# The first attention layer of a vision tower: projection in another order, convolution read from PSUM, f16 parts, keys folded into queries

**Profiler page.** One profiled execution on the slowest core, in us unless ns is written; L12 is line 12 of the kernel. 1 busy time (PEld: TensorE's weight loads), 2 busy tenths in 40 slices (PEclk: granted clock), 3 DMA queues, 4 the chain that ended last, 5 costly groups with the idle time before them and its releaser, 6 DMA issues.

```text
span 580.5 us, 11548 instructions
## 1 busy us (share of the span) xinstructions
PE 517.8 (89%) x4331; PEld 397.0 (68%) x4331; DVE 413.1 (71%) x880; ACT 306.7 (53%) x604; POOL 105.9 (18%) x91
## 2 busy tenths in 40 slices
PE   6898678399899999999999999999997994999765
PEld 4576357267677777777777777777774684977444
DVE  0538688836688777887787777777777778636777
ACT  1425775734455655556544554545544376573742
POOL 6927039030000000000000000000021696210000
PEclk9989988688999999999999999999998895568879
DMA  8702000010345354453543534435300000000001
GB/s 316 302 6 95 1 2 2 1 55 0 112 157 192 118 169 138 151 192 114 175 157 131 192 123 165 153 135 192 125 14 1 2 2 0 3 1 2 1 1 42
DMA packets 12608, 54.25 MB, mean 93 GB/s; under 512 B 2016, under 2 KB 2656, under 8 KB 12064
## 3 DMA queue, kind: packets, MB, share of 16 engines
q1 hardware_dynamic: 12576, 53.84, 27.0%
HBM read 53.08 MB, written 0.76 MB: 93 GB/s over the span
## 4 chain that ended last, share of the span: by engine, by line
PE 76%; DVE 14%; ACT 6%; issue 3%; DMA 1%; POOL 0%; SPq 0%; DVEq 0%; ACTq 0%
PE bank L719 33%; PE bank L738 17%; PE bank L577 3%; PE bank L558 2%; PE bank L809 2%; PE bank L826 2%; PE bank L697 2%; DVE arena L1743 2%; ACT arena L1110 2%; PE bank L934 1%; PE bank L537 1%; PE bank L863 1%; PE bank L912 1%; PE bank L852 1%; PE bank L529 1%
## 5 line engine op out<-in xcount | busy, mean ns | idle before, releaser
L719 PE MATMUL bank<-arena 128*128 128x296 f16 x1560 | 217.2, 289 | 0.0
L719 PEld LDWEIGHTS bank<-arena 128*128 128x128 f16 x1560 | 152.7, 98 | 43.7
L738 PE MATMUL bank<-arena 128*128 128x296 f16 x780 | 119.5, 289 | 3.3 <-DVE arena L1515 3.3
L1563 DVE TENSOR_TENSOR arena<-arena 128x296 f32<-128x296 f32 x128 | 61.6, 481 | 60.0 <-ACT arena L1133 57.3
L1133 ACT ACTIVATE arena<-bank 128x296 f32<-128x296 f32 x130 | 53.6, 412 | 86.5 <-PE bank L719 86.5
L738 PEld LDWEIGHTS bank<-arena 128*128 128x128 f16 x780 | 75.7, 98 | 26.6 <-DVE arena L1515 5.0
L1114 ACT ACTIVATE arena<-stage 128x768 f16<-128x768 f32 x64 | 53.7, 842 | 46.1 <-PE bank L738 46.1
L1511 DVE TENSOR_TENSOR arena<-arena,bank 128x296 f32<-128x296 f32 x130 | 60.0, 462 | 4.4
L494 POOL TENSOR_TENSOR wup<-l1w,wraw 128x1024 f16<-128x1024 f32 x3 | 6.4, 2126 | 308.2 <-ACT wraw L1167 308.2
L1515 DVE TENSOR_TENSOR arena<-arena 128x296 f16<-128x296 f32 x130 | 61.5, 473 | 0.3 <-ACT arena L1140 0.3
L1544 DVE TENSOR_TENSOR arena<-stage,arena 128x768 f16<-128x768 f32 x62 | 59.0, 951 | 0.0
(11 more groups left out here) (281 smaller groups left out, 788.0 us busy)
## 6 DMA issues: line engine op xcount, KB each, us to landing
stage<-w_experts SPq DMA_DIRECT2D x32, 768.0 KB, 5.6
arena<-mask_rows SPq DMA_DIRECT2D x31, 592.0 KB, 4.2
arena<-patches SPq DMA_DIRECT2D x3, 576.0 KB, 6.0
l1w<-l_w SPq DMA_DIRECT2D x1, 1536.0 KB, 15.3
wup<-w_up SPq DMA_DIRECT2D x1, 1024.0 KB, 8.8
wraw<-ffn_w SPq DMA_DIRECT2D x1, 1024.0 KB, 13.2
wup<-ffn_w SPq DMA_DIRECT2D x1, 1024.0 KB, 5.0
arena<-tok_w SPq DMA_DIRECT2D x3, 256.0 KB, 5.0
```

Of the source, the lines that this page charges most:

```text
L719: mm = pe.matmul(dst[:, 0:HT], w[:, slot, w_at], half(x, k, hf), start=n == 0, stop=n == 5)
L738: mm = pe.matmul(bank[2 * hf + m][:, 0:HT], w[:, slot, w_at], x[:, hf, :], start=False, stop=last and i == 2, skip_group_check=True)
L1563: d.tensor_tensor(gated[:, hf, :], sg[:, hf, :], mask_ring[:, j, hf * HT:(hf + 1) * HT], ALU.mult).then_inc(gated_done, 1)
```

**Timings so far.**

| what | value |
|---|---|
| time, median of 3 runs (lowest, highest) | 584.68 us (582.54, 598.59) |
| time of the profiled execution, its span | 582.18 us, 580.5 us |
| PE busy, share of the span | 517.8 us, 89% |
| DVE busy | 413.1 us, 71% |
| ACT busy | 306.7 us, 53% |
| POOL busy | 105.9 us, 18% |
| mean granted TensorE clock | 0.914 |
| share of the chain that ended last: PE bank L719, L738 (experts' loop) | 33%, 17% |

**Task.**

```python
def _headwise(x, w):                       # blocks of 4 channels
    xh = x.reshape(B, S, NHP, QKV_BLK)
    return jnp.einsum('bshd,hod->bsho', xh, w).reshape(B, S, -1)
...
x_inner = x @ w_up.T
x_m, z = jnp.split(x_inner, 2, axis=-1)    # 512 and 512 channels
xc = causal depthwise convolution of x_m, 4 taps
xc = jax.nn.silu(xc)
q = _headwise(xc, w_q)
k = _headwise(xc, w_k)
v = _headwise(x_m, w_v)
ifg_in = jnp.concatenate([q, k, v], axis=-1)
igp = (ifg_in @ w_ig.T + b_ig).transpose(0, 2, 1)
fgp = (ifg_in @ w_fg.T + b_fg).transpose(0, 2, 1)
...
log_f = jax.nn.log_sigmoid(fgp)
lc = jnp.concatenate([jnp.zeros((B, NH, 1), x.dtype), jnp.cumsum(log_f, axis=-1)], axis=-1)
log_fg_mat = lc[:, :, 1:, None] - lc[:, :, None, 1:]
log_D = log_fg_mat + igp[:, :, None, :]    # causal: -inf above the diagonal
max_log_D = jnp.max(log_D, axis=-1, keepdims=True)
D = jnp.exp(log_D - max_log_D)
qk = jnp.einsum('bhsd,bhtd->bhst', qh, kh) / float(np.sqrt(DH))
C = qk * D
normalizer = jnp.maximum(jnp.abs(C.sum(-1, keepdims=True)), jnp.exp(-max_log_D))
h = jnp.einsum('bhst,bhtd->bhsd', C / (normalizer + EPS), vh)
...
h_state = (norm(h) * ln_w + skip * xc) * jax.nn.silu(z)
return h_state @ w_down.T
```

**Change tried.** The chunks of x_m are projected first, both halves of a chunk, into PSUM pairs of banks laid out by images; z follows. ScalarE writes the convolution's first tap and the high f16 part of x_m from PSUM; VectorE adds the other three taps from PSUM and writes the low part; all four chunks are its own. The products of the gates' weights with the block weights (now 8 columns) and Wq^T Wk are made before the projection and split in f16 parts. The state after the convolution serves as the keys, written as two f16 parts, so that only queries are multiplied, by Wq^T Wk. Values, gate sums and queries are three f16 matmuls each. The gate sums are turned by matmuls, so that softplus works on 74 x 32 values; the cumulated sum is a matmul with a triangle of ones, the running maximum a scan over 32 partitions of 74. The block-diagonal weights come by DMA already spread out. The two passes that sum the magnitudes of the feed-forward weights, and the small steps behind them, move behind the first layer.

```diff
@@ loads
-            for dst, src in ((blk[:, :, :], blocks), (blk_t[:, :, :], blocks_t), (wg[:, :, :], w_gates),
-                             (wdn[:, :, :], w_down)):
-                sp.dma_start(dst, src).then_inc(ld_attn, 16)
+            for dst, src in ((bd_t, blocks_t), (gate_w, w_gates), (bd_v, blocks)):
+                sp.dma_start(dst, src).then_inc(ld_blocks, 16)
+            sp.dma_start(wdn[:, :, :], w_down).then_inc(ld_attn, 16)
...
@@ GpSimd
-            pool.memset(v[64:128, :, :, :], 0.0).then_inc(v_zeroed, 1)
+            pool.memset(v_words[64:128, :], 0.0).then_inc(v_zeroed, 1)
...
+            pool.wait_ge(ld_blocks, 48)
+            pool.wait_ge(xulo_done, 2)
+            pool.tensor_copy(bdv_hl[:, 0, :, :], bd_v).then_inc(bdv_high, 1)
+            pool.wait_ge(bdv_high, 1)
+            pool.tensor_tensor(bdv_hl[:, 1, :, :], bd_v, bdv_hl[:, 0, :, :], ALU.subtract).then_inc(bdv_done, 1)
+            pool.wait_ge(bdv_done, 1)
...
@@ TensorE
+            pe.wait_ge(ld_blocks, 48)
+            for c in range(INNER_C):
+                at = bank[6][:, c * 8:(c + 1) * 8]
+                pe.matmul(at, bd_t[:, c, :], gate_w[:, c, :], start=True, stop=False)
+                pe.matmul(at, bd_t[:, 4 + c, :], gate_w[:, 4 + c, :], start=False, stop=True)
+            for c in range(INNER_C):
+                mm = pe.matmul(bank[6][:, (4 + c) * 8:(5 + c) * 8], bd_t[:, 8 + c, :], gate_w[:, 8 + c, :],
+                               start=True, stop=True)
+            mm.then_inc(geff_mm, 1)
+            for c in range(INNER_C):
+                mm = pe.matmul(bank[7][:, c * 128:(c + 1) * 128], bd_t[:, c, :], bd_t[:, 4 + c, :], start=True, stop=True)
+            mm.then_inc(form_mm, 1)
+
+            def up(m, dst, hf):
                 for k in range(DC):
                     for i, (ww, xw) in enumerate(PARTS):
-                        mm = pe.matmul(bank[n % 4][:, 0:HT], up_hl[:, ww, k, m * 128:(m + 1) * 128],
-                                       xu_hl[:, xw, k, hf * HT:(hf + 1) * HT], start=k + i == 0, stop=k == DC - 1 and i == 2)
+                        mm = pe.matmul(dst, up_hl[:, ww, k, m * 128:(m + 1) * 128], images(half(xu_hl[:, xw], k, hf)),
+                                       start=k + i == 0, stop=k == DC - 1 and i == 2)
+                return mm
+
+            pe.wait_ge(up_lo_done, 1)
+            for c in range(INNER_C):
+                if c == INNER_C - 1:
+                    pe.wait_ge(geff_done, 1)
+                    pe.wait_ge(form_done, 1)
+                for hf in range(2):
+                    pe.wait_ge(xulo_done, hf + 1)
+                    mm = up(c, hidden_images(c, 1, hf), hf)
                 mm.then_inc(up_mm, 1)
-
-
-            pe.wait_ge(bd_done, 1)
+            pe.wait_ge(xmlo_done, 1)
+            pe.wait_ge(conv_done, 1)
+            for n in range(8):
+                if n >= 2:
+                    pe.wait_ge(zs_done, n - 1)
+                up(INNER_C + n // 2, hidden_images(0, 1, n % 2), n % 2).then_inc(z_mm, 1)
+
+            def part(x, w, c, at, size):
+                at += (w * INNER_C + c) * T
+                return x[:, at:at + size]
+
+            def gate_sums(x, c, of, first=False, last=False):
+                for hf in range(2):
+                    for i, (gw, xw) in enumerate(PARTS):
+                        mm = pe.matmul(bank[4 + hf][0:2 * INNER_C, 0:HT], geff_hl[:, gw, of + c, :], part(x, xw, c, hf * HT, HT),
+                                       start=first and i == 0, stop=last and i == 2)
+                return mm
+
+            def values(g):
+
+                for c in range(INNER_C):
+                    for i, (xw, vw) in enumerate(PARTS):
+                        mm = pe.matmul(bank[V_BANKS[g]][:, c * DH:(c + 1) * DH], part(xm_hl, xw, c, g * GT, 128),
+                                       bdv_hl[:, vw, c, :], start=i == 0, stop=i == 2)
+                mm.then_inc(v_mm, 1)
+
+            def queries(c):
+                for hf in range(2):
+                    for i, (fw, xw) in enumerate(PARTS):
+                        mm = pe.matmul(hidden_images(c % 2, 1, hf), form_hl[:, fw, c, :], images(part(k_hl, xw, c, hf * HT, HT)),
+                                       start=i == 0, stop=i == 2)
+                mm.then_inc(q_mm, 1)
+
+            pe.wait_ge(conv_done, 3)
             for c in range(INNER_C):
-                pe.matmul(bank[6][:, c * 64:(c + 1) * 64], bd_t[:, c, :], wg[:, c, :], start=True, stop=False)
-                pe.matmul(bank[6][:, c * 64:(c + 1) * 64], bd_t[:, 4 + c, :], wg[:, 4 + c, :], start=False, stop=True)
+                pe.wait_ge(xmlo_done, c + 1)
+                gate_sums(xm_hl, c, 4, first=c == 0)
+            pe.wait_ge(bdv_done, 1)
+            values(0)
+            values(1)
             for c in range(INNER_C):
...
+                pe.wait_ge(klo_done, c + 1)
+                mm = gate_sums(k_hl, c, 0, last=c == INNER_C - 1)
+            mm.then_inc(gsum_mm, 1)
             pe.wait_ge(zs_done, 8)
...
+            queries(0)
+
+            gates = bank[4][:, 0:2 * GH].rearrange("p (k g c) -> p k g c", k=2, g=G)
+            pe.wait_ge(gsum_done, 2)
+            for g in range(G):
+                mm = pe.matmul(gates[0:GT, :, g, :], gsum[:, g * GT:(g + 1) * GT],
+                               ident[0:2 * INNER_C, 0:2 * INNER_C].rearrange("p (k c) -> p k c", k=2), start=True, stop=True)
+            mm.then_inc(gates_mm, 1)
+            pe.wait_ge(vlo_done, 2)
+            queries(1)
+            pe.wait_ge(conv_done, 4)
+            values(2)
+            pe.wait_ge(qlo_done, 1)
+            queries(2)
+
+            a_row, nsum = bank[4][0:GH, 128:128 + GT], bank[4][0:GH, 256:256 + GT]
+            pe.wait_ge(gate_vec, NLOG)
+            pe.matmul(a_row, gts[:, 0, :], ident[0:GT, 0:GT], start=True, stop=False)
+            pe.matmul(a_row, lf[:, 3, :], lower[:, :], start=False, stop=True)
+            pe.matmul(nsum, lf[:, 3, :], lower[:, :], start=True, stop=True).then_inc(cum_mm, 1)
+            pe.wait_ge(qlo_done, 2)
+            queries(3)
+            values(3)
+            for g in range(4, G):
...
@@ TensorE, in scores(g)
-                    pe.wait_ge(wabs_done, 2)
-                    pe.matmul(bank[7][:, 64:66], ones[:, :], wabs[:, :], start=True, stop=True).then_inc(wmean_mm, 1)
...
@@ TensorE, after layer_norm(1)
+            pe.wait_ge(wabs_done, 2)
+            pe.matmul(bank[0][:, 0:2], ones[:, :], wabs[:, :], start=True, stop=True).then_inc(wmean_mm, 1)
...
+            pe.wait_ge(wmean_done, 1)
             clear(0).then_inc(down_mm, 1)
@@ ScalarE
+            a.wait_ge(geff_mm, 1)
+            a.activation(geff_hl[:, 0, :, :].rearrange("p n k -> p (n k)"), bank[6][:, 0:64], ACT.Copy).then_inc(geff_high, 1)
+            a.wait_ge(form_mm, 1)
+            a.activation(form_hl[:, 0, :, :].rearrange("p n m -> p (n m)"), bank[7][:, :], ACT.Copy).then_inc(form_high, 1)
+            a.activation(root_warm[:, 6:7], eps_col[:, :], ACT.Silu)
+
+            for c in range(INNER_C):
+                a.wait_ge(up_mm, c + 1)
+                a.activation(images(cacc[:, c, :]), hidden_images(c), ACT.Identity, bias=col("conv_b", c),
                              scale=col("conv_w", c * CONV + CONV - 1)).then_inc(conv_first, 1)
...
+                a.activation(images(xm_hl[:, c * T:(c + 1) * T]), hidden_images(c), ACT.Copy).then_inc(xm_high, 1)
...
+            gate_half(0, 1)
+            state(0)
+            gate_half(2)
+            state_high(0)
+            gate_half(3, 4)
+            state(1)
+            gate_half(5)
+            state_high(1)
+            gate_half(6, 7)
+            for c in (2, 3):
+                state(c)
+                state_high(c)
             a.wait_ge(v_zeroed, 1)
...
+            values_high(0, 1)
...
+            queries_high(0)
             a.wait_ge(gate_vec, ABSF)
             a.activation(lf[:, 1, :], lf[:, 0, :], ACT.Exp, scale=-1.0).then_inc(act_step, 1)
             a.wait_ge(act_step, 1)
-            a.activation(lf[:, 1, :], lf[:, 1, :], ACT.Ln, bias=ones[0:INNER_C, 0:1]).then_inc(gate_act, 1)
-            parts_high(4, 5)
-            a.wait_ge(gate_vec, AROW)
-            a.activation(a3[0:INNER_C, 0:T], arow[:, :], ACT.Copy).then_inc(gate_act, 1)
-            a.wait_ge(gate_vec, MROW)
-            a.activation(m3[0:INNER_C, 0:T], mrow[:, :], ACT.Copy, scale=-1.0).then_inc(gate_act, 1)
-            parts_high(6, 7)
-            for i, parts in enumerate((a3, m3)):
-                a.wait_ge(gate_vec, REST[i])
-                a.activation(mid[:, i, :], rrow[:, i, :], ACT.Copy).then_inc(gate_act, 1)
-            for i, parts in enumerate((a3, m3)):
-                a.wait_ge(gate_act, MIDS[i])
-                a.activation(parts[32:32 + INNER_C, 0:T], mid[:, i, :], ACT.Copy).then_inc(gate_act, 1)
-            parts_high(*range(8, 16))
+            a.activation(lf[:, 1, :], lf[:, 1, :], ACT.Ln, bias=ones[0:GT, 0:1]).then_inc(gate_act, 1)
```

(117 more changed lines are left out.)

266 lines of the change are left out of this document (95 added, 171 removed).

**Forecast.** No engine was taken as full; short handed-on steps before the scores bound the stretch. Scores about 14 us earlier, minus 0.9 and plus 1 to 1.5 for the moved mean, net about 13.5: 571 of 584.7 us, range 564 to 577.

**Effect.** The edit saved 1.5% of the run time.

Over 13 runs each, the changed kernel takes 580.19 us in the median (574.69 to 583.33) and the kernel before 591.25 us (582.54 to 598.59). The ratio is 0.9846, with a 95% interval of 0.9801 to 0.9890: faster by 1.5%, or about 9 us. The ratio leaves out, as disturbed, runs more than 1.5% above the fastest of their kernel, six of the 13 before and two of the 13 after; over all 13 the medians lie 11.1 us apart. Of the three runs that the prediction started from (582.54, 584.68 and 598.59 us), two were the shortest of these 13 and one the longest, so their median of 584.68 us was 6.6 us too low as a base.

A forecast was written before the change was run, and what follows sets the result against it.

The forecast's parts named there:

- The engines hand work on in short steps: From 42.4 to 82.1 us before the scores: no engine is full, and the second stretch lies wholly on the path.
- The products of the weights: Before the projection: folding the weights was forecast to add about 2 us, with the new path starting at 29.3.
- first chunk: Start of the new path: the first chunk of the projection was forecast at 32.3 us, at the low rate.
- VectorE's taps: Convolution on VectorE: three taps at 0.94 us and one low part per chunk, forecast done at 47.5 us.
- gates' sums turned: Behind the keys' low parts: gate sums and their turning were forecast done at 54 us.
- last split: End of the gates' chain: softplus, cumulated sums and splits, between the query parts, were forecast done at 62 us.
- scores 72.1 (68): End of the new path: the last values, bound by two engines in turn, were forecast to end at 68 us.
- VectorE's four chunks: Convolution on VectorE: four times about 3.5 us, from the first chunk at 32.3 us to 47.5 us.
- the way from the keys' low parts to the turned gate sums: Between convolution and gates: low parts of keys to 50.5 us, then gate sums and their turning to 54 us.
- The mean of the feed-forward weights: Moved behind the second layer norm, before the first expert: minus 0.9 us before the scores, plus 1 to 1.5 us there.
- 13.5 us less: Whole kernel: net gain of about 13.5 us, 571 of 584.7 us, with chance 0.70 of over 2% faster.

**Why the prediction was right in kind and wrong in size.**

The main cause of the outcome: the scores of the first layer start 10.0 us earlier (72.1 instead of 82.1 us), because the gates' chain became short and the convolution runs beside the projection. Of the 10.0 us, 4.3 are won before VectorE's first step on the gate sums (58.7 instead of 63.0 us), although the products of the weights stand in front, and 5.7 from there to the scores (13.4 instead of 19.1 us). Both causes were shown by taking one away. With steps of the old width put beside the narrow gates, the scores start at 84.0 us and the kernel's ratio to the kernel before goes from 0.985 to 1.012: the gain is gone. With the convolution made to wait until all four chunks are projected, the scores start at 76.8 us and the ratio is 0.997. The two losses, 12.0 and 4.8 us at the scores (16.3 and 7.9 us in the medians of one chip, at lower mean clocks than the changed kernel had), add up to more than the gain: both lie on one chain, the dummy steps were partly slower than the old ones, and the change pays for something as well, the products of the weights. What the three f16 products in place of one f32 product, the keys without matmuls and the dropped copies give was not measured apart.

- The engines hand work on in short steps, and this chain lies wholly on the path to the scores: right. The gates' steps lasted 15.2 us before, with VectorE busy for 13.0 of them, and last 7.5 us after. Of 15.9 us of dummy work put into that chain, 14.9 us came out as a longer way to the scores.
- The products of the weights (Wq^T Wk and the gates' weights with the block weights) before the projection cost about 2 us: this is the term that failed. TensorE needs 6.8 us for these sixteen f32 products (27.1 to 33.9), all at a granted clock of 0.50, 1.2 GHz; the projection waits behind them. Moved behind the second chunk of the projection, in a trace with a clock of 0.95 there, they took 3.8 us. The projection started at 33.9 us where 29.3 was forecast, and with the products left out at 29.2: they cost the projection 4.7 us. The other 2.1 us of them filled a time in which it would have waited for its input. That the input was ready later than in the kernel before (29.2 instead of 27.4 us) was in no term either: the layer norm began 0.6 us later in these traces, and its last four matmuls ran at 1.2 GHz (2.55 us instead of two times 0.77).
- From there the sum was 3 to 5 us late throughout: first chunk 37.2 (forecast 32.3), VectorE's taps done by 50.5 (47.5), gates' sums turned at 58.7 (54), last split 66.1 (62), scores 72.1 (68). Hence 10.0 us earlier instead of 14. Two terms missed by about 2 us and cancelled: VectorE's four chunks took 13.3 us instead of 15.2, and the way from the keys' low parts to the turned gate sums 5.4 us instead of 3.5. Without the products the scores start at 67.9 us. That this is the forecast to 0.1 is partly luck, as the forecast had 2 us for them.
- The mean of the feed-forward weights, moved in front of the first expert, adds 1 to 1.5 us there: wrong. Its slow step took 0.24 us beside an idle GpSimd instead of 1.39 beside a busy one, and all of it ended at 129.5 us, under the router's products; the experts' first matmul followed these at once. The other shift, both sums of magnitudes on ScalarE (112.7 to 116.7), was hidden under the down projection (108.5 to 118.9).
- The time: 13.5 us less were forecast, a ratio of 0.977; measured was 0.9846 (0.9801 to 0.9890), about 9 us, and 11.1 us between the medians of 13 runs each. The larger part of the miss in absolute time is the base: the forecast of 571 us started from a median of 584.7 of three runs, and the kernel before had 591.25 us over 13. In these medians 6.6 us of the miss are the base and 2.4 us the gain; by the ratio the gain alone was 4.5 us short. The range of 564 to 577 us left no room for that, and the measured 580.2 lies outside.
- From the scores to the experts the changed kernel took 58.6 and 59.3 us in its two traces, the kernel before 56.8 and 60.8. The 56.8 us had 24 us at the low clock, the other three 34 or 35. So the 1.8 us that seem to be given back there between the first traces go with the clock, and no cost of the moved work shows.
- Except for the first chunk, no term of the sum was for the clock, and that was the gravest omission for the range. The code behind the experts is the same in all eight traces and took 144.1 us with 63 us of it at 1.2 GHz up to 154.2 us with 89; the kernel before alone shows 144.3 and 149.6, the changed one 150.5 and 144.9. Whoever compares only the first traces of the two kernels finds 1.9 us and thinks that the gain was given back in the tail. It was not the change: second traces of the same two kernels, in runs of 596.1 and 577.2 us, have spans 18.9 us apart (594.4 and 575.5), and the changed kernel was the one with the shorter tail. Traces with about the same tail lie 5.0 us apart (580.5 and 575.5, tails of 144.3 and 144.9) and 15.8 us (594.4 and 578.6, tails of 149.6 and 150.5): the kernel before also varies ahead of the tail, its experts starting at 138.9 or 146.3 us, those of the changed kernel at 130.7 or 131.3. Part of that is the multiplication on GpSimd that the change removes: where it began before VectorE's step on the input, the projection of the kernel before started at 29.8 instead of 27.4 us.

What stays open: whether the 4.1 us that the scores win without the weight products reach the end. The ratios, 0.982 and 0.985, have overlapping intervals; so has the variant with the products behind the second chunk, 0.976 (0.957 to 0.995). Up to the last gate or up product of the experts the 4.1 us were still there, and behind it the clock was low for longer. Whether that is chance or follows from the earlier start is not shown, nor how often GpSimd comes first in runs of the kernel before.

**What to carry to other kernels.**

A setup product in front of work that others wait for is priced at the clock that its stretch has: 6.8 us of small f32 matmuls in front of the projection ate 4 of the 14 us that the new order was worth. Moving them is not enough: behind the second chunk they held up the third in the trace, and the times at an equal clock leave it 1 to 2 us of gain, as an estimate. A serial chain across engines is shortened by making each step narrow, here 74 x 32 and 32 x 74 values instead of 4 x 592, since its steps add up whatever the busy shares say: 15.2 us became 7.5. Before a time is forecast, the kernel's own spread is looked at in more than three runs, and two traces of each kernel are compared before a gain is said to be lost somewhere.

**What the runs showed of the hardware.**

- TensorE's granted clock, in the changed kernel, was 0.51 from 24 to 38 us, which is 1.2 GHz but for the edges, with the engine busy for all 14.0 us of it; before it fell, from 20 to 24 us, the engine was busy for 3.3 of 4 us at full clock. It was 0.50 again from 474.5 to 522.5, where it fell in a wait of 3.9 us for GpSimd; in the kernel before this second stretch ran from 480 to 518 and began in the same wait. The Trainium skill, "TensorE: Matmul & The Clock Gate", section "What's actually happening", says that the low level is the default and activity lifts it. The fall in the wait at 474.5 fits that; the first stretch, full of work and low for 14 us, shows that being busy by this profile was not enough.
- VectorE was slowed by GpSimd. While GpSimd multiplied the block weights, in the kernel before, the two low parts of the normed input took 0.77 and 3.18 us where VectorE had started first, and 3.06 and 3.34 us where GpSimd had; with GpSimd idle, in the changed kernel, both took 1.62 us. The Trainium skill, "SBUF — State Buffer", section "SBUF: two separate sides", says that GpSimd and VectorE share a pair of ports, and that of a VectorE operation with two SBUF inputs and a GpSimd operation that reads SBUF the one that starts first holds them to its end; these rows agree.
- A matmul of 8 columns is not cheap in f32: two instructions of 128 x 8 took 0.43 us at 1.2 GHz from one pair's start to the next, with the weight load as busy as the matmul (6.77 of 6.84 us).
